# Zero-padding the head products to 128 rows, moving a table load, and adding three filler products

## The edit

The copies of keys and queries of the heads are multiplied over all 128 rows instead of 32; the 96 lower rows of `k_t` and `q_t` are set to zero by GpSimd behind the cross-attention's first half, and the copies wait for that. (The transposes of the values still use 32 rows.) ScalarE's table load for the root stands behind its copies of the cross-attention's heads instead of ahead of them. Two filler products are added ahead of the transposes of the values, and one more in the last group of fillers, ahead of the channel mix.

```diff
--- before.py
+++ after.py
@@ -215,7 +215,7 @@
             "c_set ct_hi_set ct_lo_set cr_hi_set cr_lo_set qk_mm s_set top_set tr_mm dg_set bc_mm sub_set p_set "
             "p_hi_set p_lo_set acc_set acc_scaled pv_mm pv_last sum_mm u_act u_dve o_mm a_set bv_added y_mm y_mean_mm "
             "res_half wo_sum wo_mean x1_set cen_split mix_split relu_split proj_q proj_k proj_v km_set spread_mm "
-            "ek_sub ek_exp eq_sub eq_exp ksum_mm k_rows q_over q_rows v_rows_t vt_mm v_copied g_mm g_set "
+            "ek_sub ek_exp eq_sub eq_exp ksum_mm k_rows q_over q_rows rows_zero v_rows_t vt_mm v_copied g_mm g_set "
             "g_last_set q_heads heads_mm share_set h_mean h_added h_mm o_last_set x2_set r_mixed mix_k k_mm r_mm "
             "gate_set f_mm fin_set zero_set stored").split()}
         in_ct = [sem(f"in_ct{i}") for i in range(len(CT_LOADS))]
@@ -596,16 +596,18 @@
             pe.matmul(ps[:, 6, 0:KT * TQ], const[:, C_GROUP, :], eq[:, :, 0:TQ],
                       start=True, stop=True).then_inc(S["heads_mm"], 1)
 
+            stay_busy(2, 0)
             pe.wait_ge(S["v_rows_t"], HPT)
             v_flat = v_t[0:HD, :, :, :].rearrange("p t j m -> p (t j m)")
-            k_flat = k_t[0:HD, :, :, :].rearrange("p t j m -> p (t j m)")
-            q_flat = q_t[0:HD, :, :].rearrange("p t c -> p (t c)")
+            k_flat = k_t[:, :, :, :].rearrange("p t j m -> p (t j m)")
+            q_flat = q_t[:, :, :].rearrange("p t c -> p (t c)")
             for g in range(NG + 1):
                 n = P if g < NG else H
                 last = pe.transpose(ps[0:n, 1, g * HD:(g + 1) * HD], v_flat[:, g * P:g * P + n], const[0:HD, C_ID, 0:HD])
             last.then_inc(S["vt_mm"], 1)
             stay_busy(2, 0)
 
+            pe.wait_ge(S["rows_zero"], 2)
             pe.wait_ge(S["k_rows"], HPT)
             pe.wait_ge(S["q_rows"], HPT)
             pe.wait_ge(S["q_heads"], 1)
@@ -633,7 +635,7 @@
             pe.matmul(ps[:, 0, TQ - 1:TQ], avg[0:H, :], share[0:H, TQ - 1:TQ], start=True, stop=True).then_inc(S["h_mean"], 1)
 
 
-            stay_busy(4, 7)
+            stay_busy(5, 7)
             pe.wait_ge(in_w["f_k"], 16)
             pe.wait_ge(S["pad_set"], 1)
             pe.wait_ge(S["mix_k"], 1)
@@ -779,13 +781,12 @@
             for part in range(2):
                 for half in range(2):
                     weight_part("f_v", part, half)
-            load_table(ACT.Sqrt)
-
             act.wait_ge(S["o_mm"], 2)
             act.wait_ge(S["zero_set"], 3)
             for j in range(HPT // 2, HPT):
                 o = slice(HD * j, HD * (j + 1))
                 act.activation(a_t[o, MPH:KT, 0:TQ], ps[o, 4:6, j * TQ:(j + 1) * TQ], ACT.Copy).then_inc(S["a_set"], 1)
+            load_table(ACT.Sqrt)
 
 
             deviation(1)
@@ -799,6 +800,7 @@
             act.activation(ek[:, :, :], ek[:, :, :], ACT.Exp).then_inc(S["ek_exp"], 1)
 
             act.wait_ge(S["ek_exp"], 1)
+            act.wait_ge(S["rows_zero"], 2)
             for j in range(HPT):
                 act.activation(k_t[0:HD, :, j, :], ek[HD * j:HD * (j + 1), :, :].rearrange("p m t -> p t m"),
                                ACT.Copy).then_inc(S["k_rows"], 1)
@@ -1156,6 +1158,7 @@
             dve.wait_ge(S["dve_chain"], r_k_set)
             dve.wait_ge(S["q_over"], 1)
 
+            dve.wait_ge(S["rows_zero"], 2)
             for j in range(HPT):
                 if j == HPT - 1:
                     dve.wait_ge(S["heads_mm"], 1)
@@ -1304,6 +1307,11 @@
                 pool.tensor_tensor(w_sb["w_k"][:, kt, :], w_sb["w_k"][:, kt, :], w_parts["w_k"][:, 0, kt, :],
                                    ALU.subtract).then_inc(rest_set["w_k"], 1)
 
+            pool.wait_ge(S["pv_mm"], PAIRS)
+            pool.wait_ge(S["acc_set"], 1)
+            pool.memset(k_t[:, :, :, :], 0.0).then_inc(S["rows_zero"], 1)
+            pool.memset(q_t[:, :, :], 0.0).then_inc(S["rows_zero"], 1)
+
             pool.wait_ge(S["wo_sum"], 1)
             pool.tensor_tensor(wo_mean[:, :, :], over(wo_sum[:, :], P), tiles_over(avg[:, :], MPH),
                                ALU.mult).then_inc(S["wo_mean"], 1)
```

## The program it belongs to

```python
def _L0_attn_ref(input_seq_embs, W_Q, W_K, W_V):
    ...
    Q = (input_seq_embs @ W_Q.T).reshape(B, L, H, hd)      # H = 16 heads of hd = 32
    K = (input_seq_embs @ W_K.T).reshape(B, L, H, hd)
    V = (input_seq_embs @ W_V.T).reshape(B, L, H, hd)
    sK = jax.nn.softmax(jnp.swapaxes(K, -1, -2), axis=-1)
    tran_V = jnp.einsum('bldh,blhe->blde', sK, V)
    out = jnp.einsum('blhd,blde->blhe', jax.nn.softmax(Q, axis=-1), tran_V)
    return out.reshape(B, L, d)
...
x = x + _L0_xattn_ref(_layernorm(x, axis=-1), ctx_1024, ctx_1024, ...)
x = x + _L0_attn_ref(_layernorm(x, axis=-1), L0_attn_W_Q, L0_attn_W_K, L0_attn_W_V)
x = x + _L0_ffn_ref(_layernorm(x, axis=-1), ...)
```

## Where the time went without the edit

| | |
|---|---|
| time, median of 3 (lowest to highest) | 158.68 us (158.08 to 158.72) |
| the profiled execution: time, span of its slowest core | 157.69 us, 155.9 us |
| spans of the 8 cores | 153.2 to 155.9 us |
| PE, DVE, ACT, POOL busy on the slowest core | 95%, 76%, 54%, 7% |
| chain that ended last | PE 83%, DVE 7%, ACT 6%, issue 2% |

### Its profile

How to read it: one execution, slowest core, us unless ns; L and a number is a source line. 1 busy time by engine, 2 the same in 40 slices (tenths; PEclk the granted TensorE clock), 3 DMA queues, 4 the chain that set the end, 5 groups by cost and what they waited for, 6 DMA issues and landing times.

```text
span 155.9 us, 3145 instructions; the slowest of 8 cores (153.2 to 155.9 us)
## 1 busy us (share of the span) xinstructions
PE 148.6 (95%) x1298; PEld 143.5 (92%) x1298; DVE 118.4 (76%) x220; ACT 84.0 (54%) x147; POOL 10.6 (7%) x29
## 2 busy tenths in 40 slices
PE   7999899998999999999999999999999799989992
PEld 7998799998998999999999999999999699766991
DVE  0445644769789999797599989999799378876674
ACT  3266564768497387733675671642754504835400
POOL 5100000000000000020000000256000100000000
PEclk9999999999999999999999999999999999985799
DMA  7799999994000000039999300524443000000000
GB/s 94 256 285 336 364 317 337 328 343 181 0 4 0 2 0 4 0 76 309 260 305 326 141 4 0 164 105 118 156 137 132 0 6 4 0 0 0 0 4 17
DMA packets 4333, 19.93 MB, mean 128 GB/s; under 512 B 864, under 2 KB 992, under 8 KB 2400
## 3 DMA queue, kind: packets, MB, share of 16 engines
q1 hardware_dynamic: 4176, 19.73, 40.6%
q10 hardware_dynamic: 144, 0.01, 0.1%
HBM read 19.68 MB, written 0.07 MB: 127 GB/s over the span
## 4 chain that ended last, share of the span: by engine, by line
PE 83%; DVE 7%; ACT 6%; issue 2%; POOL 0%; DVEq 0%; POOLq 0%
PE ps L422 9%; PE ps L428 9%; PE ps L423 9%; PE ps L388 9%; PE ps L392 8%; PE ps L384 8%; PE ps L303 4%; PE ps L323 3%; PE ps L464 2%; PE ps L335 2%; PE ps L501 2%; PE ps L510 2%; PE ps L360 2%; DVE cr_lo L903 2%; DVE ct_lo L897 2%
## 5 line engine op out<-in xcount | busy, mean ns | idle before, releaser
L422 PE MATMUL ps<-p_hi,cr_hi 128*128 128x264 f32 x120 | 31.0, 289 | 0.0
L423 PE MATMUL ps<-p_hi,cr_lo 128*128 128x264 f32 x120 | 30.4, 284 | 0.0
L423 PEld LDWEIGHTS ps<-p_hi,cr_lo 128*128 128x128 f32 x120 | 22.7, 189 | 0.0
L422 PEld LDWEIGHTS ps<-p_hi,cr_hi 128*128 128x128 f32 x120 | 22.6, 188 | 0.0
L384 PE MATMUL ps<-qp_hi,ct_hi 128*128 128x264 f32 x128 | 21.7, 290 | 0.4 <-ACT qp_hi L680 0.3
L388 PE MATMUL ps<-qp_hi,ct_lo 128*128 128x264 f32 x128 | 21.1, 286 | 0.9 <-DVE ct_lo L897 0.9
L392 PE MATMUL ps<-qp_lo,ct_hi 128*128 128x264 f32 x128 | 20.8, 284 | 0.0
L686 ACT ACTIVATE sc<-ps 128x264 f32<-128x264 f32 x32 | 12.5, 392 | 14.3 <-PE ps L392 13.7
L428 PE MATMUL ps<-p_lo,cr_hi 128*128 128x264 f32 x120 | 19.5, 284 | 0.0
L388 PEld LDWEIGHTS ps<-qp_hi,ct_lo 128*128 128x128 f32 x128 | 17.7, 188 | 1.4 <-DVE ct_lo L897 1.4
L384 PEld LDWEIGHTS ps<-qp_hi,ct_hi 128*128 128x128 f32 x128 | 17.7, 188 | 1.0 <-issue 0.8
(11 more groups left out here) (203 smaller groups left out, 248.0 us busy)
## 6 DMA issues: line engine op xcount, KB each, us to landing
cr_raw<-in_ctx_r SPq DMA_DIRECT2D x4, 1024.0 KB, 24.2
ct_raw<-in_ctx_t SPq DMA_DIRECT2D x3, 1024.0 KB, 14.3
wq_sb<-in_wq SPq DMA_DIRECT2D x4, 256.0 KB, 6.4
wkt_sb<-in_wkt SPq DMA_DIRECT2D x2, 512.0 KB, 8.9
w_q_sb<-in_w_q SPq DMA_DIRECT2D x1, 1024.0 KB, 5.7
w_k_sb<-in_w_k SPq DMA_DIRECT2D x1, 1024.0 KB, 9.8
wv_sb<-in_wv SPq DMA_DIRECT2D x1, 1024.0 KB, 13.9
wo_sb<-in_wo SPq DMA_DIRECT2D x1, 1024.0 KB, 15.5
```

The lines of the kernel that those rows point to most:

```text
L422: pe.matmul(o, cr_hi[:, t, d], hi, start=t == 0, stop=False)
L423: pe.matmul(o, cr_lo[:, t, d], hi, start=False, stop=False)
```

## Expected

The prediction took the kernel to end with its slowest core, slowed by a clock that fell on thin work. Sum: 158.68 - 2.2 (clock) - 0.35 (table load) + 0.1 (fifth filler) = about 156.2 us, range 154.9 to 158.5.

## On the chip

The kernel now needs 1.7% less time.

The changed kernel takes 155.69 us (155.53 to 156.07) against 158.5 us (158.08 to 158.72) before, in runs taken together: ratio 0.9834, 95% interval 0.9801 to 0.9868. The profiled execution took 156.07 us, with a span of 154.3 us on its slowest core.

A forecast was written before the change was run, and what follows sets the result against it.

The forecast's parts named there:

- in their middle: Core 3, head products: the clock is at half speed, 1.2 GHz, between 140 and 142 us, with TensorE shown busy.
- the price of the clock: Slowest core 3 against core 5: the fallen clock costs up to 2.7 us, of which 2.2 us was taken as gain.
- the products of one and 16 rows: Thin products still there after the change; given as the reason to take 2.2 us rather than all 2.7 us.
- the 0.59 us of idle time ahead of the transposes: TensorE idle on core 3, read with the 32-row copies as thin work; two products fill it, at most 0.59 us free.
- The table load: ScalarE's 1.28 us load for the root, moved behind the copies, meets no one: 0.35 us gained on every core's chain.
- The fifth filler: Last run of fillers: one more product, about 0.47 us at half clock, half at full, partly in a wait; charged 0.1 us.
- The memsets on GpSimd: The two memsets lie far ahead of their readers; no term in the sum.
- The prediction's way to a slower kernel: Clock falls as before; three products, up to 0.47 us each, delay transposes and channel product: about 159.5 us; slower 0.06.

## Review

### Why the prediction was right

**The main cause: TensorE's clock no longer falls in the second stage.** Before, a core that was hit went down to a granted clock of 0.50, which is 1.2 GHz, behind the 32-row head products. In the profiled execution that was at about 139.2 us on core 3 and 138.8 us on core 4, just as those products ended, and not in their middle as the prediction has it. On core 3 it came back at about 146 us. It cost core 3 2.30 us by the end of the channel mix. About a third of the cores were hit (87 of 248), and in all 31 runs counted the slowest of the eight was such a core. After the change none of 32 was. With only the 128 rows, and likewise with only the two early fillers, the kernel took 156.15 us against 158.19 us: 2.04 us.

The prediction read the difference between two cores' spans, 2.7 us, as the price of the clock, and took 2.2 us of it. The size was right, but the reason for not taking all of it was not. It gave the products of one and 16 rows, which would leave some of the fall; none was left. Instead, 0.44 us of the 2.7 us was a lag that the core had before the fall, and with the clock held another core with such a lag is the slowest: after the change the spans still reach from 153.1 to 154.3 us. That this came to nearly the 2.2 us was in part luck.

The Trainium skill, TensorE: Matmul & The Clock Gate, section "What's actually happening", says that a gate lets the clock run at 1.2 or 2.4 GHz by how busy TensorE has been of late. The trace agrees as to the two levels, 0.50 and 1.00. The trace's own busy time does not tell the two kernels' head products apart, though: with the same products in the same order at 1.16 to 1.17 us, the clock fell with 32 rows and held with 128, 96 of them zeros.

**Which part does it: either.** The prediction named both the 32 rows and the 0.59 us of idle time ahead of the transposes, and did not tell them apart. Rows alone kept the clock with the idle time still at 0.59 us; fillers alone kept it with 32 rows, but for 2 of 32 cores with a short fall (mean clock 0.989). With both left out of the changed kernel the clock fell again (26 of 64 cores) and the time was 158.14 us, against 158.21 us before on that chip. Zeroing the rows without using them left 158.05 us and 29 of 72 cores hit. So the change is more than was needed, and the two gains do not add. The two early fillers cost nothing: with them alone the transposes still waited 0.15 us for ScalarE, where they had waited 0.59 us.

**The table load: right.** The load of the root's table moved behind ScalarE's copies. The forecast was 0.35 us on every core from ScalarE starting its copies together with VectorE. The gap ahead of the first product with the output weights went from 0.96 to 0.61 us, and the load moved alone gave a ratio of 0.9964 (0.9942 to 0.9986), 0.57 us with 0.35 us in the interval. The load takes 1.28 us in the trace. The Trainium skill, ScalarE: Activation LUTs, section "What ACT_TABLE_LOAD costs", has about 1283 ns for it, as here, and a drain that makes 2.66 us in all; here the activation behind the load starts 1.29 to 1.30 us after the load began (123.39 to 124.69 us), and the measurement decides.

**The fifth filler: slightly over-priced.** The prediction charged 0.1 us for the one product more ahead of the channel mix. At full clock it costs nothing, as it falls into the wait for the mixed tokens, whose rest went from 0.54 to 0.33 us. At half clock it costs 0.43 us, so it is free only because the rest of the change keeps the clock. Alone it took the kernel to 158.46 us against 158.19 us, which is no change within the interval (ratio 0.9996, 0.9971 to 1.0022).

**The sum.** Predicted 156.2 us, measured 155.69 us. From the runs it is 2.04 us for the clock and 0.35 us for the load, 2.4 us together; the ratio of 0.9834 is 2.6 us, with 2.1 to 3.2 us in its interval. Of the 0.5 us between forecast and measurement, 0.2 us is the kernel before itself, 158.5 us where it was compared and 158.68 us in the prediction, and 0.1 us the filler; the rest is within the interval. The memsets on GpSimd showed no cost, as forecast. The prediction's way to a slower kernel, about 159.5 us, does not come out of its terms: 158.68 us and three products of 0.47 us, less 0.35 us for the load, is 159.7 us, or 159.2 us if the 0.59 us of idle time is taken off. No run had the three products and a fallen clock.

### What to carry to other kernels

When cores with equal work end apart, compare their granted clock stretch by stretch first: an event that hits one core in three is nearly certain to hit one of eight, and so the slowest (here in 31 of 31 runs). Most of its price is in the time, but not all: here 2.04 of 2.30 us, since without it another core is the slowest. A TensorE that is shown busy can still lose its clock: look at both the idle time and the products of few rows in the stretch ahead of the fall, and try the cheapest cure alone, as here either did. Fillers belong where TensorE waits for another engine. Here they were free there at full clock, and at half clock, where the wait was gone, the fifth cost 0.43 us, nearly its whole length.

### What was not expected of the hardware

Rows of zeros were enough to hold the clock: the head products over 128 rows took 1.17 us against 1.16 us over 32, and they took the cores at 0.978 from 46 of 120 to 0 of 32 on one chip. The fall has a second, shorter form: at full speed but for one stretch, with a mean clock of 0.989. It cost core 0 of the kernel before about 0.9 us: its span is 1.0 us longer than core 5's (154.2 against 153.2 us), and it was 0.1 us behind at the head products. Its stretches:

```profile
139.00:141.00 2.00, 2.00 (x15) 1.79 (x16) 1.27 (x8) 0.65 (x5) 0.00 (x0) 1.00 0.00 0
141.00:143.00 2.00, 2.00 (x6) 0.86 (x7) 1.80 (x7) 1.59 (x3) 0.00 (x0) 0.50 0.00 0
143.00:145.00 2.00, 2.00 (x13) 2.00 (x13) 1.40 (x5) 0.48 (x2) 0.00 (x0) 0.64 0.00 0
```

Here the clock falls at about 141 us, behind the second products too and not at their start as on core 3, and it is back before 145 us. What decides which cores are hit is open: core 3, which fell, and core 5, which did not, ran the same instructions ahead of it, 0.44 us apart.
